# Clamps left out of the quantised layer, and the first steps of two stages reordered

## The diff under test

It has three parts. In the quantised layer the clamps to -128, 127, -32768 and 32767 are left out: scaling and adding the rounding constant (MAGIC) become one VectorE instruction where there were two. In the experts stage only the first two batches of x are requested ahead of the list of chosen experts; the third follows the weights of batch 0, and the other five those of batch 1. In the second attention the first loads, fills and splits stand in another order, the reciprocal deviations of batch 0 are taken after two fills and not after all eight, the two halves of turned queries and the first three projections have a bank each, all value tiles are projected before the first maxima, and the selectors are written between the splits of the second group. A helper that nothing calls is removed as well.

```diff
             sp.dma_start(x_sb[:, 0:QT, :], x_view[:, 0:QT, :]).then_inc(s_x0, 16)
             sp.dma_start(wr[:], d["wr"].rearrange("(c k) n -> k c n", k=P)).then_inc(s_const, 16)
             sp.dma_start(br[:], d["br"]).then_inc(s_const, 16)
-            for b in range(1, B):
-                sp.dma_start(x_sb[:, b * QT:(b + 1) * QT, :], x_view[:, b * QT:(b + 1) * QT, :]
-                             ).then_inc(s_xrest, 16)
+            def load_x(first, last, landed):
+                for b in range(first, last):
+                    sp.dma_start(x_sb[:, b * QT:(b + 1) * QT, :], x_view[:, b * QT:(b + 1) * QT, :]
+                                 ).then_inc(landed, 16)
+            load_x(1, 2, s_x1)
             sp.wait_ge(s_rt, 8)
             sp.dma_start(chosen_row[:], chosen[:]).then_inc(s_row, 16)
             sp.wait_ge(s_row, 16)
-            with sp.Fori(0, B // 2) as i:
+            def load_two(i, first):
                 for u in range(2):
-                    sp.wait_ge(s_x, QT * (2 * i + u))
+                    if not first:
+                        sp.wait_ge(s_x, QT * (2 * i + u))
...
+                    if first and u == 0:
+                        load_x(2, 3, s_x2)
+            load_two(0, True)
+            load_x(3, B, s_xrest)
+            with sp.Fori(1, B // 2) as i:
+                load_two(i, False)
...
             dve.wait_ge(s_x0, 16)
             normalise_batch(0)
-            dve.wait_ge(s_xrest, 16 * (B - 1))
-            with dve.Fori(0, B - 1) as b:
+            for b, landed, count in ((0, s_x1, 1), (1, s_x2, 1), (2, s_xrest, B - 3)):
+                dve.wait_ge(landed, 16 * count)
+                normalise_batch(b + 1)
+                update(b)
+            with dve.Fori(3, B - 1) as b:
                 normalise_batch(b + 1)
                 update(b)
             update(B - 1)
...
+        first_banks = [ps_x[:], ps_m[:, 0, :], ps_m[:, 1, :]]
+        FIRST_PROJECTIONS = (1, 8, 15)
...
-            sp.dma_start(raw_v[:, 0], d["v1_w"][0:P]).then_inc(s_raw, 16)
-            sp.dma_start(raw_v[0:DC1, 1], d["v1_w"][P:DC]).then_inc(s_raw, 16)
-            sp.dma_start(wqp[:], d["q1_wp"].rearrange("(c k) g n -> k c g n", k=P)).then_inc(s_const, 16)
-            for t, a in ((bqp, "q1_b"), (bvp, "v1_bp"), (bv, "v1_b"), (bo, "o1_b")):
-                sp.dma_start(t[:], d[a]).then_inc(s_const, 16)
-            sp.dma_start(wo[:], d["o1_w"].rearrange("(c p) n -> p c n", p=P)).then_inc(s_const, 16)
...
             load_context(0)
-            sp.wait_ge(s_fill, FILLS)
+            sp.dma_start(wqp[:], d["q1_wp"].rearrange("(c k) g n -> k c g n", k=P)).then_inc(s_const, 16)
+            for t, a in ((bqp, "q1_b"), (bvp, "v1_bp"), (bv, "v1_b"), (bo, "o1_b")):
+                sp.dma_start(t[:], d[a]).then_inc(s_const, 16)
+            sp.dma_start(raw_v[:, 0], d["v1_w"][0:P]).then_inc(s_rawv, 16)
+            sp.dma_start(raw_v[0:DC1, 1], d["v1_w"][P:DC]).then_inc(s_rawv, 16)
+            sp.dma_start(wo[:], d["o1_w"].rearrange("(c p) n -> p c n", p=P)).then_inc(s_const, 16)
+            sp.wait_ge(s_fill, 3)
             spread(0, 0)
...
             pe.sem_inc(s_pv, KT)
             for c in range(DCH):
-                if c:
-                    pe.wait_ge(s_xnT, c)
-                turn_queries(0, c)
-            pe.wait_ge(s_xnT, DCH)
+                turn_queries(0, c, first_banks[c])
             pe.wait_ge(s_ctx, 48)
-            pe.wait_ge(s_const, 16 * NCONST)
+            pe.wait_ge(s_wl, 2)
+            pe.wait_ge(s_wh, 3)
+            pe.wait_ge(s_fill, 1)
+            for c in range(3):
+                if c < DCH:
+                    pe.wait_ge(s_xnT, c + 1)
+                else:
+                    pe.wait_ge(s_const, 16 * NCONST)
+                project(0, 0, c, bank=first_banks[c])
             pe.wait_ge(s_wl, 4)
-            pe.wait_ge(s_fill, FILLS)
-            for c in range(3):
-                project(0, 0, c)
+            pe.wait_ge(s_wh, 6)
+            pe.wait_ge(s_fill, 2)
             for t in range(KT):
                 project_v(0, t)
-                for c in range(CMB * t // KT, CMB * (t + 1) // KT):
-                    max_scores(0, 0, c)
-                if t in (1, 3, 5):
-                    pe.wait_ge(s_lo, 3 + t // 2)
-                    project(1, 1, t // 2)
+            pe.wait_ge(s_lo, 3)
+            for c in range(CMB):
+                max_scores(0, 0, c)
+                if c in FIRST_PROJECTIONS:
+                    project(1, 1, FIRST_PROJECTIONS.index(c))
             pe.wait_ge(s_lo, 6)
+            pe.wait_ge(s_fill, FILLS)
             max_rows(0, 0)
             pe.wait_ge(s_sel, 2 * GH)
...
-            act.wait_ge(s_raw, 64)
-            for whole, high, second, _low in split_tasks():
-                nc.scalar.copy(high, whole).then_inc(s_wh, 1)
-                if second is not None:
-                    nc.scalar.copy(second, whole).then_inc(s_wh, 1)
+            tasks = list(split_tasks())
+            def split_weights(which):
+                for whole, high, second, _low in which:
+                    nc.scalar.copy(high, whole).then_inc(s_wh, 1)
+                    if second is not None:
+                        nc.scalar.copy(second, whole).then_inc(s_wh, 1)
+            def fill_selectors(u, h):
+                nc.scalar.mul(vs[3 * QD:P, u, h, :],
+                              ident[3 * QD:P, 3 * QD + h:3 * QD + h + 1].to_broadcast([QD, NK]), -1.0
+                              ).then_inc(s_sel, 1)
+            act.wait_ge(s_raw, 32)
+            split_weights(tasks[0:2])
             for c in range(DCH):
-                keep_turned(0, c)
+                keep_turned(0, c, first_banks[c])
             act.wait_ge(s_const, 16 * NCONST)
-            for n in range(2):
-                for c in range(3):
-                    split_high(n, n, c)
-            for u in range(2):
-                for h in range(GH):
-                    nc.scalar.mul(vs[3 * QD:P, u, h, :],
-                                  ident[3 * QD:P, 3 * QD + h:3 * QD + h + 1].to_broadcast([QD, NK]), -1.0
-                                  ).then_inc(s_sel, 1)
+            split_high(0, 0, 0, first_banks[0])
+            act.wait_ge(s_rawv, 32)
+            split_weights(tasks[2:4])
+            for c in (1, 2):
+                split_high(0, 0, c, first_banks[c])
+            for c in range(3):
+                fill_selectors(0, c)
+                split_high(1, 1, c)
+            fill_selectors(0, 3)
+            for h in range(GH):
+                fill_selectors(1, h)
             act.wait_ge(s_fill, FILLS)
             keep_max_rows(0, 0)
...
+            def split_weights(which):
+                for n in which:
+                    whole, high, _second, low = tasks[n]
+                    dve.wait_ge(s_wh, n // 2 * 3 + n % 2 + 1)
+                    nc.vector.tensor_tensor(low, whole, high, ALU.subtract).then_inc(s_wl, 1)
+            tasks = list(split_tasks())
+            normalise_batch(0)
+            split_weights((0, 1))
+            dve.wait_ge(s_const, 16 * NCONST)
+            split_low(0, 0, 0, first_banks[0])
+            split_weights((2, 3))
+            for c in (1, 2):
+                split_low(0, 0, c, first_banks[c])
             nc.vector.memset(ps_o[:], 0.0).then_inc(s_oz, 1)
-            normalise_batch(0)
-            for n, (whole, high, _second, low) in enumerate(split_tasks()):
-                dve.wait_ge(s_wh, n // 2 * 3 + n % 2 + 1)
-                nc.vector.tensor_tensor(low, whole, high, ALU.subtract).then_inc(s_wl, 1)
-            dve.wait_ge(s_const, 16 * NCONST)
-            for c in range(3):
-                split_low(0, 0, c)
             for t in range(KT):
                 keep_v(0, t)
-                if t in (2, 4, 6):
-                    split_low(1, 1, t // 2 - 1)
-                for c in range(CMB * t // KT, CMB * (t + 1) // KT):
-                    take_max(0, 0, c)
+            for c in range(CMB):
+                if c - 3 in FIRST_PROJECTIONS:
+                    split_low(1, 1, FIRST_PROJECTIONS.index(c - 3))
+                take_max(0, 0, c)
             combine(0, 0)
             dve.wait_ge(s_tr, DCH)
             normalise_batch(1)
...
-            fills = [(qs[3 * QD:P, 0].bitcast(F32), 0.0), (qs[3 * QD:P, 1].bitcast(F32), 0.0),
-                     (v_all[:, :, :, HD1:VW], 0.0), (v_all[:, :, :, HD1:HD1 + 1], 1.0),
-                     (qz[:].bitcast(F32), 0.0), (mcol[:, :, 0:3 * QD].bitcast(F32), 0.0), (wvp[DC1:P, 3].bitcast(F32), 0.0),
-                     (wv[DC1:P, 3].bitcast(F32), 0.0)]
+            fills = [(wvp[DC1:P, 3].bitcast(F32), 0.0), (wv[DC1:P, 3].bitcast(F32), 0.0),
+                     (qz[:].bitcast(F32), 0.0), (mcol[:, :, 0:3 * QD].bitcast(F32), 0.0),
+                     (qs[3 * QD:P, 0].bitcast(F32), 0.0), (qs[3 * QD:P, 1].bitcast(F32), 0.0),
+                     (v_all[:, :, :, HD1:VW], 0.0), (v_all[:, :, :, HD1:HD1 + 1], 1.0)]
```

(81 more changed lines are left out.)

## The program it belongs to

```python
x = x + _L0_xattn_ref(_layernorm(x), ctx_768, ...)   # 16 heads of 64, 1024 keys
x = x + _L0_ffn_ref(_layernorm(x), Wr, br, W1, b1, W2, b2)
x = x + _L1_xattn_ref(_layernorm(x), ctx_768, ...)   # 16 heads of 16, queries against v
x = x + _L1_ffn_ref(_layernorm(x), W_in, b_in, W_out, b_out)

def _L0_ffn_ref(x, Wr, br, W1, b1, W2, b2):           # two of eight experts for each batch
    scores0 = x[:, 0, :] @ Wr + br
    _, idx = jax.lax.top_k(scores0, 2)
    h = gelu(einsum('bsd,bkde->bkse', x, W1[idx]) + b1[idx][:, :, None, :])
    o = einsum('bkse,bkef->bksf', h, W2[idx]) + b2[idx][:, :, None, :]
    return jnp.sum(o, axis=1) / 2

def quantize_a16(x):                                  # W_in and W_out: the same with 127 and -128
    scale = 32767.0 / jnp.clip(jnp.max(jnp.abs(x)), 1e-08, None)
    return jnp.clip(jnp.round(x * scale), -32768.0, 32767.0) / scale

hidden = gelu(quantize_a16(x) @ W_in_sim + b_in)
out = quantize_a16(hidden) @ W_out_sim + b_out
```

## The kernel as it stood

| what | before |
| --- | --- |
| time, median of 3 runs | 3534.97 us |
| time of the profiled execution | 3538.93 us |
| its span in the profile | 3537.1 us |
| TensorE (PE) busy | 3266.3 us, 92% |
| VectorE (DVE) busy | 2383.8 us, 67% |
| ScalarE (ACT) busy | 1675.0 us, 47% |
| GpSimd (POOL) busy | 1294.1 us, 37% |
| first attention, from the trace | 0 to about 2006 us |
| experts | about 2010 to 2164 us |
| second attention | about 2164 to 3286 us |
| quantised layer | about 3287 us to the end |

### One profiled run, no edit

The page is one execution under the profiler, slowest core; times in us unless marked ns, Lnnn a source line. Parts: engine busy times, 40 slices in busy tenths (PEclk is TensorE's granted clock), DMA queues, the critical chain, the costliest instruction groups (busy, mean ns, idle before and its releaser), DMA issues. The chain is left out here.

```text
span 3537.1 us, 49438 instructions
## 1 busy us (share of the span) xinstructions
PE 3266.3 (92%) x14300; PEld 1892.3 (53%) x14300; DVE 2383.8 (67%) x3762; ACT 1675.0 (47%) x1904; POOL 1294.1 (37%) x609
## 2 busy tenths in 40 slices
PE   6999999999999999999999596899999999999576
PEld 4556556555565565565555354455555555554366
DVE  4675675665756756746656243777788778876799
ACT  3443443443434434434434121656556566566376
POOL 1764764756647647746656422000000000000101
PEclk9999999999999999999999897999999999999698
DMA  7564554545544545535355223334334333343202
GB/s 179 118 142 114 119 136 111 129 107 132 131 127 116 132 114 128 138 100 137 98 134 127 81 83 85 86 91 105 88 92 100 93 92 96 97 93 72 67 18 77
DMA packets 265101, 379.07 MB, mean 107 GB/s; under 512 B 35944, under 2 KB 170672, under 8 KB 265008
## 3 DMA queue, kind: packets, MB, share of 16 engines
q1 hardware_dynamic: 265008, 378.06, 43.2%
HBM read 82.22 MB, written 27.26 MB: 31 GB/s over the span
## 5 line engine op out<-in xcount | busy, mean ns | idle before, releaser
L863 POOL TENSOR_TENSOR a_prob_sum<-a_prob_sum,a_prob 128x1024 f32<-128x1024 f32 x384 | 924.2, 2407 | 113.7 <-ACT a_prob L588 88.2
L588 ACT ACTIVATE a_prob<-a_t 128x1024 f32<-128x1024 f32 x512 | 518.2, 1025 | 741.8 <-PE a_t L433 734.5
L1619 DVE TENSOR_REDUCE a_mhalves<-a_m 128x1 f32<-128x512 f32 x1024 | 689.6, 688 | 189.1 <-PE a_m L1370 187.2
L731 DVE TENSOR_REDUCE a_mhalves<-a_m 128x1 f32<-128x512 f32 x1024 | 688.7, 690 | 170.7 <-PE a_m L397 153.0
L1531 ACT ACTIVATE a_prob<-a_t 128x1024 f32<-128x1024 f32 x512 | 498.7, 1023 | 145.5 <-PE a_t L1390 140.6
L1370 PE MATMUL a_m<-a_vh,a_qz 128*128 128x512 f32 x1024 | 463.6, 464 | 36.7 <-DVE a_mhalves L1619 19.9
L440 PE MATMUL a_o<-a_prob,a_v_pair 128*64 128x512 f32 x2048 | 495.4, 605 | 0.0
L397 PE MATMUL a_m<-a_kh_n,a_qz 128*128 128x512 f32 x1024 | 408.1, 429 | 22.0 <-DVE a_mhalves L731 9.8
L863 POOL TENSOR_TENSOR a_prob_sum<-a_prob 128x1024 f32<-128x1024 f32 x64 | 151.6, 2369 | 597.1 <-ACT a_prob L588 597.1
L1370 PEld LDWEIGHTS a_m<-a_vh,a_qz 128*128 128x128 f32 x1024 | 189.9, 189 | 325.1 <-DVE a_mhalves L1619 246.8
L425 PE MATMUL a_t<-a_q_hl,a_k_hh 128*128 128x512 f32 x1024 | 334.6, 408 | 10.5 <-DMA a_k_hh<-a_kh_n 10.1
(11 more groups left out here) (242 smaller groups left out, 4135.0 us busy)
## 6 DMA issues: line engine op xcount, KB each, us to landing
a_k_hh<-a_kh_n SPq DMA_DIRECT2D x256, 256.0 KB, 4.5
a_k_lm<-a_kl_n SPq DMA_DIRECT2D x128, 256.0 KB, 4.9
a_v_pair<-a_v_all SPq DMA_DIRECT2D x64, 512.0 KB, 5.2
a_vs<-a_vh SPq DMA_DIRECT2D x256, 128.0 KB, 2.3
a_wk<-wk_parts SPq DMA_DIRECT2D x64, 256.0 KB, 2.8
a_q_hl<-a_qz SPq DMA_DIRECT2D x128, 128.0 KB, 2.4
a_q_hm<-a_qz SPq DMA_DIRECT2D x128, 128.0 KB, 2.4
a_q_hl<-a_ql_n SPq DMA_DIRECT2D x128, 128.0 KB, 2.4
```

Of the source, the lines that this page charges most:

```text
L588: nc.scalar.activation(prob[:, t % RING], ps_t[t % 2][:, :, :], ACT.Exp, scale=SCALE0).then_inc(s_exp, 1)
L731: nc.vector.tensor_reduce(mhalves[:, qt, hd, n:n + 1], ps_m[:, n, :], AX.X, ALU.max).then_inc(s_max, 1)
L863: nc.gpsimd.tensor_tensor(acc, prob[:, (t - 1) % RING] if t == 1 else acc, prob[:, t % RING], ALU.add).then_inc(s_acc, 1)
L1619: nc.vector.tensor_reduce(mhalfs[:, u, qt, h, k:k + 1], ps_m[:, k, :], AX.X, ALU.max).then_inc(s_max, 1)
```

## Forecast, written ahead of the run

VectorE was taken to bound the quantised layer's last part, queued x loads the experts' start, fills and one shared bank the second attention's start; 20 + 4 + 10 + 11 = 45 us, from 3535 to 3490 us, range 3479 to 3502 us.

## Measured

The kernel now needs 0.96% less time.

The changed kernel takes 3501.6 us (median of four runs, 3500.03 to 3506.42). Its ratio to the kernel before, measured beside it, is 0.9904, with a 95% interval of 0.9887 to 0.9921. Against the median of 3534.97 us that is 33 us less; against the four runs of before that stand beside it (3536.63 us) it is 35 us less. The profiled execution took 3500.03 us with a span of 3498.2 us, 38.9 us less than the 3537.1 us of the kernel before. The table splits those 38.9 us. Each border is an instruction's start in the order of time: the request of the first rows for the experts, the first load of the second attention, the loop's first scores, the last store of x, the first scaling of x, the last step of the largest hidden value, and the span's end.

The account below looks back on a forecast made before the run.

Parts of the forecast that it names:

- the last part: Quantised layer's last part, bound by VectorE: removing its 21.9 us second rounding step was to gain 20 us.
- The experts' start: Start of the experts stage: with one x load ahead, the list goes sooner and takes about 2 us; 10 us gained.
- the second attention's start: Until the loop starts: some 6 us of fills leave the path, projections stop waiting for one bank; 11 us gained.
- The part before it: Quantised layer before its last part: one rounding instruction less per batch, much hidden behind ScalarE's gelus; 4 us gained.
- The shorter preparation of the first weights: Quantised layer, first weights: the saved rounding step was to fall into a wait for x and give nothing.

## Review

### Why the gain was as large as it was

The time came out at 3501.6 us, where 3490 us was predicted with a range of 3479 to 3502 us. The direction was right. The size was not: 45 us were forecast, and 33 to 35 us were measured. The step that failed is one that the forecast left out: nothing was said of the second attention's loop over batches, which was taken to run as before because no instruction in it was changed. It lost 14.3 us. Two terms of the sum were also of the wrong size, 20 us that came as 28.5 us and 4 us that came as 1.3 us. That the time still came out just inside the range is luck: the sum as forecast, with the loop's loss, gives about 3504 us, outside the range, and the surplus of the last part made up for a good half of that loss.

**What the time is made of.** The main cause of the faster kernel is the missing clamps. With them alone removed the kernel took 3507.4 us, a ratio of 0.9915 to the kernel before. The experts' start gave 9.3 us and the second attention's start 12.3 us in the trace, and the second attention's loop took 14.3 us back, so that reordering both starts is worth 7.3 us net in the trace. The two medians are 5.8 us apart (3507.4 and 3501.6), with intervals of their ratios that overlap.

**The loop that nobody touched.** Writing out three batches of the experts made VectorE's program 60 instructions longer ahead of that loop. After that VectorE stood still for 3 us at each of the five returns to the loop's head, 15.0 us in all, put down to issue, and 21 packets of instructions were moved in 600 us of the loop where there had been none. With 60 instructions that do nothing added to the kernel before, at the same distance ahead of the loop, the same waits appeared (14.9 us), the loop took 1068.1 us in place of 1054.2, and the kernel 3550.8 us in place of 3537.2. With 68 such instructions added to the changed kernel the waits went and the loop took 1054.5 us, and the kernel was 7.5 us faster than the changed one, though these instructions cost 5.9 us where they stand. The place of the loop in the program is thereby shown to be the cause. The stall itself is 1.7 us more idle time of VectorE in each pass; the other 1.1 us or so come behind it, while TensorE's granted clock is 0.50 and its matmuls of the scores take 1.05 us for two and not 0.62. The low clock was there in both kernels with the stall (0.66 over the ten microseconds after the return) and in neither without it (1.00); no run has the one without the other, so this split is read from the traces. That VectorE waits there for its own instructions is read from the packets and from the word issue; how long a stretch an engine holds was not measured.

**The last part of the quantised layer.** It was predicted to give 20 us of the 21.9 us that the second step took, because VectorE never rested there and ScalarE waited for it. The limit was read rightly and the size was too small: the part gained 28.5 us. The missing term was GpSimd's addition of the output bias: in six of eight batches a scaling of VectorE that met it took 2.9 us and not 0.75. The clamps' removal moved those additions under other instructions. With the additions nearly left out, removing the clamps gave 17.3 us, so 11.2 us of the 28.5 are that contention. The row that told of it stood in the trace of the kernel before: the mean scaling took 1142 ns, and the mean clamping of the same size only 684.

**The part before it.** 4 us were predicted and 1.3 us came. The view is that ScalarE's activations set the pace there, and it is read from the trace alone: in the changed kernel VectorE waits for one ahead of 27 of its maxima (7.5 us in all), and in the kernel before ahead of 16 (4.7 us). The shorter preparation of the first weights was predicted to fall into the wait for x, and it did: 54.0 us before and 54.1 after, while VectorE's wait for x grew from 2.6 to 3.9 us.

**The experts' start.** 10 us were predicted and 9.3 us came, by the mechanism told: with one load of x ahead of it and not seven, the list of chosen experts was sent 3.7 us sooner after the stage's first load, and the first weights were asked for 2.8 us after it and not 8.5 us.

**The second attention's start.** 11 us were predicted and 12.3 us came, only in part by the way told. Some 6 us were to come from taking GpSimd's fills off the path of the deviations, the rest from banks of their own for the first projections. Counted from the stage's first load, the deviations did come 7.5 us sooner, but VectorE's scaling of the first rows, now beside those fills, took 8.0 us in place of 1.4, so that the scaled rows came only 0.9 us sooner. 8.8 us came between those rows and the first spread queries, where the first projections have a bank each and the weights are split in another order, and 2.6 us from there to the first scores. No run separates the parts of that new order, so which of them gave the 8.8 us stays open.

The gains forecast for the last part, the part before it, the experts' start and the second attention's start were 20, 4, 10 and 11 us, 45 in all. Measured in the trace they were 28.5, 1.3, 9.3 and 12.3 us, 51.4 in all. The loop's 14.3 us bring that to 37.1 us, and 1.7 us ahead of the experts, which the change does not touch, to the 38.9 us between the two spans, within rounding.

### What to carry to other kernels

A change that lengthens an engine's program ahead of a large loop can slow that loop without touching it. After such a change, look for idle time put down to issue at each return to the loop's head and for packets of the instruction queues inside the loop, look at TensorE's granted clock just behind each return, and compare where the loop begins in each engine's program. Before writing iterations out, ask what lies behind them. And where one engine is saturated, the mean of an instruction compared with another of the same shape tells roughly how much of its time is contention (1142 against 684 ns here, and 751 against 692 ns with the additions left out), which a change of order may give back or take.

### What the runs showed of the hardware

A loop of 363 instructions on VectorE moved no instruction packet in 600 us when it began at number 730 or 858 of its program. When it began at 790 there was a stall of 3 us at each of the five returns to its head, and some five packets in each pass (88 less 62, over five). Each packet of that queue carries about 8.2 KB (0.72 MB in 88).

TensorE's granted clock fell behind that stall of VectorE, during which TensorE was busy for 1.18 us of 3: it was 0.66 over ten microseconds, where it was 1.00 without the stall.

Instructions that only wait for a semaphore already reached cost about 0.1 us each on VectorE: from the memset ahead of them to the first statistics it was idle for 7.0 us with 67 of them and for 6.2 us with 59.

The four scalings of rows took 7.97 us beside GpSimd's fills and 1.38 us without them; no run moved the fills alone.
